# A transformer layer pair on one core: q and k spread piece by piece, other loads behind the first spreading, and another order at the end of the last batch

**Profile.** One profiled execution on the slowest core, in us unless ns is written; L12 is line 12 of the kernel. 1 busy time (PEld: TensorE's weight loads), 2 busy tenths in 40 slices (PEclk: granted clock), 3 DMA queues, 4 the chain that ended last, 5 costly groups with the idle time before them and its releaser, 6 DMA issues.

```text
span 524.7 us, 11407 instructions
## 1 busy us (share of the span) xinstructions
PE 474.2 (90%) x3784; PEld 347.5 (66%) x3784; DVE 362.3 (69%) x1553; ACT 265.3 (51%) x490; POOL 270.7 (52%) x513
## 2 busy tenths in 40 slices
PE   3992599889999999979999989999999999999766
PEld 1451277557766776768677877788778877676455
DVE  3662677678849998876965896859576866685233
ACT  5574086737752787635534546436444643164320
POOL 4688168727641785337434375358334643463330
PEclk9997599999999999999999999999999999999778
DMA  8929821540057006470325113430433041400101
GB/s 271 171 90 262 195 81 34 151 123 3 3 142 213 11 23 205 144 196 1 96 75 166 41 50 96 132 93 11 134 98 87 25 118 57 128 3 23 62 0 41
DMA packets 42850, 50.58 MB, mean 96 GB/s; under 512 B 6140, under 2 KB 31484, under 8 KB 42748
## 3 DMA queue, kind: packets, MB, share of 16 engines
q1 hardware_dynamic: 39432, 47.89, 32.8%
q10 hardware_dynamic: 3360, 1.97, 1.7%
HBM read 20.08 MB, written 4.19 MB: 46 GB/s over the span
## 4 chain that ended last, share of the span: by engine, by line
PE 61%; DVE 15%; DMA 8%; POOL 6%; ACT 5%; issue 4%; ACTq 1%; POOLq 0%; DVEq 0%
PE ps_mm L638 11%; PE ps_mm L639 10%; PE ps_mm L640 10%; PE ps_pv L747 8%; DVE masked L1154 5%; PE ps_st L721 4%; PE ps_s L703 3%; DMA xa<-x 3%; PE ps_tr L645 3%; PE ps_s L702 3%; DMA qt<-nmt 2%; DMA kt<-pieces_t 2%; PE ps_pv L645 2%; PE ps_st L723 2%; PE ps_mm L791 2%
## 5 line engine op out<-in xcount | busy, mean ns | idle before, releaser
L1154 DVE CUSTOM_DVE_ANT_0 masked<-ps_s,cbf 128x128 f32<-128x128 f32 (+1 forms) x512 | 153.0, 352 | 36.4 <-PE ps_s L703 35.4
L934 ACT ACTIVATE pt<-ps_st 128x768 f32<-128x768 f32 x128 | 103.5, 809 | 65.7 <-PE ps_st L723 48.0
L1055 POOL TENSOR_SCALAR_AFFINE_SELECT pt<-pt 128x512 f32<-128x512 f32 x128 | 82.7, 647 | 104.5 <-ACT pt L934 104.2
L702 PE MATMUL ps_s<-kt,qt 109*128 109x128 bf16 x256 | 54.4, 227 | 15.2 <-DMA kt<-pieces_t 12.5
L703 PE MATMUL ps_s<-kt,qt 109*128 109x256 bf16 x256 | 63.7, 280 | 0.0
L721 PE MATMUL ps_st<-qt,kt 112*128 112x256 bf16 x256 | 57.0, 276 | 5.6 <-DMA qt<-nmt 4.2
L747 PE MATMUL ps_pv<-pt,v 128*17 128x256 f32 (+1 forms) x1024 | 54.7, 331 | 4.7 <-DVE on L1171 2.6
L723 PE MATMUL ps_st<-qt,kt 112*128 112x128 bf16 x256 | 49.0, 218 | 0.0
L638 PE MATMUL ps_mm<-wq_h,xt_h 128*128 128x512 f32 x104 | 48.1, 462 | 0.2 <-issue 0.2
L702 PEld LDWEIGHTS ps_s<-kt,qt 109*128 109x128 bf16 x256 | 24.6, 98 | 35.6 <-issue 21.4
L943 ACT ACTIVATE ot<-ps_pv 128x256 f32<-128x256 f32 x64 | 24.4, 382 | 40.0 <-PE ps_pv L747 39.7
(11 more groups left out here) (134 smaller groups left out, 1160.0 us busy)
## 6 DMA issues: line engine op xcount, KB each, us to landing
qt<-pieces_t SPq DMA_DIRECT2D x96, 128.0 KB
kt<-pieces_t SPq DMA_DIRECT2D x84, 128.0 KB
stage<-wqkv SPq DMA_DIRECT2D x18, 256.0 KB, 3.9
xa<-x SPq DMA_DIRECT2D x4, 512.0 KB, 7.2
stage<-wout SPq DMA_DIRECT2D x8, 256.0 KB, 4.2
x<-x SPq DMA_DIRECT2D x4, 512.0 KB, 4.3
mid<-x SPq DMA_DIRECT2D x8, 256.0 KB, 2.5
xa<-mid SPq DMA_DIRECT2D x4, 512.0 KB, 4.3
```

Source lines behind the costliest of these rows:

```text
L702: pe.matmul(bank[:, 0:P], qt[0:PEAK, h, 0:P], kt[0:PEAK, h, 0:P], start=True, stop=True)
L934: nc.scalar.activation(pt[:, p % PT_RING, :, :], ps_st[:, :].rearrange("p (e f) -> p e f", e=2)[:, :, 0:SEQ + P], ACT.Exp, scale=HD ** -0. ...
L1055: nc.gpsimd.affine_select(out=w, in_=w, compare_op=ALU.is_ge, fill=0.0, base=0, pattern=[[0, 4], [1, P]], channel_multiplier=-1).then_inc( ...
L1154: ins = nc.vector.tensor_tensor_reduce(masked[:, h % 2, part], bank[:, part], cbf[:, 3 * P - keys:3 * P], 1.0, -3.0e38, ALU.add, ALU.max, ...
```

**Timings so far.**

| | before |
|---|---|
| median of 3 runs | 525.54 us (525.36 to 529.44) |
| profiled execution, its own time | 526.57 us |
| its span | 524.7 us |
| TensorE busy | 474.2 us (90%) |
| VectorE busy | 362.3 us (69%) |
| ScalarE busy | 265.3 us (51%) |
| GpSimd busy | 270.7 us (52%) |

**Task.**

```python
x = x + attn_a(layernorm(x), Wqkv, q_ln, k_ln, Wout)   # 32 heads of 16, causal, ALiBi; q, k normed over 512
x = x + ffn(layernorm(x), W_base, b_base, W_gate, A, B)
x = x + attn_b(layernorm(x), Wq, bq, Wk, bk, Wv, bv, Wo, bo)
x = x + ffn(layernorm(x), W_base, b_base, W_gate, A, B)

def attn(x):
    scores = einsum("bqhd,bkhd->bhqk", q, k) * HEAD_DIM ** -0.5   # + slopes * (k - q) in A, causal mask
    return softmax(scores) @ v @ Wout.T
def ffn(x):
    result = x @ W_base.T + b_base
    route_w = top2(softmax(x @ W_gate.T))                 # 8 experts
    return result + einsum(einsum(x, A) * route_w, B)     # rank 16 each
```

**Change tried.** The expansion is split in two steps for each half: the copies of the high piece wait for `piece_high` alone, and the copies of the mid and low pieces are each issued behind their own piece. `x2_load` of stage 0, `x_load` of stage 2, the load of the bias rows and the weight loads from the thirteenth on are ordered behind the first spreading. In the last stage (the last batch) the residual input is loaded into `xa` instead of `x2`, as soon as `xa` has been turned; the output product no longer waits for that load, only for the first 16 heads' output and for the last product of the stage before; and the base product of the first 128 tokens (`ffn`, t = 0) no longer waits for the gate product (`h`) of the second 128. The `SHIFT` table is replaced and gains two terms for the first and the last stage, and DMAs in the plan go in the order in which they became ready, so the order of work differs in all stages. Core of the diff:

```diff
+TRANSFER = dict(w_load=(0.8, 2.4), x_load=(1.5, 2.4), x2_load=(1.5, 2.4), y_store=(0.8, 1.8), row_load=(2.4, 2.4), spread_high=(1.4, 0.8),
+                spread_low=(1.4, 0.8), spread_high_k=(1.4, 0.8), spread_low_k=(1.4, 0.8))
...
-        add("w_load", (n,), "SP", 0.46, ([("x_load", 1)] if n == 3 * KC else []) +
+        add("w_load", (n,), "SP", 0.46, ([("x_load", 1), ("spread_low", 0, 1, 0), ("spread_low_k", 0, 1)] if n == 3 * KC else []) +
             [lows(n - STAGED)] +
             ([("qkv", 0, 1, (n - STAGED) // KC, KC - 1)] if n < 3 * KC + STAGED else []), landing=4.0)
...
+    add("row_load", (0,), "SP", 1.6, [("spread_low", 0, 1, 0)])
...
+            [("xt", b, 1), ("y_store", g - NB, 1)] + ([("piece_in", 3 * KC - 1)] if g == 1 else [("spread_low", 0, 1, 0)] if g == 2 else []), landing=4.0)
...
-                add(*(("expand", (g, n, u), "SP") if g or not u else ("expand_k", (g, n), "ACT")), 3.9, [("piece_low", g, 1 if a else n, u), ("st", b, PAIRS * (n + 1) - 1)], landing=2.5)
+                own = (g, n, u) if g or not u else (g, n)
+                queue = "SP" if g or not u else "ACT"
+                kind = "" if g or not u else "_k"
+                add("spread_high" + kind, own, queue, 1.95, [("piece_high", g, 1 if a else n, u),
+                                                             ("st", b, PAIRS * (n + 1) - 1)])
+                add("spread_low" + kind, own, queue, 1.95, [("piece_low", g, 1 if a else n, u), ("spread_high" + kind, *own)])
...
-        add("x2_load", (g,), "SP", 0.5, [("y_store", b, 1)] if g else [("turn", 0, 1, 1)], landing=4.0)
+        add("x2_load", (g,), "SP", 0.5, [("xt", g, 1)] if g == STAGES - 1 else [("y_store", b, 1)] if g else [("turn", 0, 1, 1), ("spread_low", 0, 1, 0)], landing=4.0)
...
-            first = [("at_low", g, 0 if ends else 1), ("x2_load", g)]
+            first, held = [("at_low", g, 0 if ends else 1)], [("x2_load", g)]
             if g % NB == 0:
                 first.append(lows((N_OUT if a else N_B + KC) - 1))
             if not a:
                 add("x2_bias", (g, t), "POOL", 1.28, [("x2_load", g)])
-                first.append(("x2_bias", g, t))
+                held.append(("x2_bias", g, t))
+            first += [("ffn", b, 1, KC)] if ends else held
...
-            add("wo_out", (g, t), "DVE", 0.69, [("wo", g, t, KC - 1)], give="products")
+            add("wo_out", (g, t), "DVE", 0.69, [("wo", g, t, KC - 1)] + held, give="products")
...
-                first = [("x2t_low", g, t), ("x2_plus", g, t), lows(N_LOW - 1), ("h", g, 1)]
+                first = [("x2t_low", g, t), lows(N_LOW - 1)] + ([] if ends else [("x2_plus", g, t)]) + ([] if ends and t == 0 else [("h", g, 1)])
...
-            add("ffn_out", (g, t), "DVE", 0.69, [("ffn", g, t, KC)], give="products")
+            add("ffn_out", (g, t), "DVE", 0.69, [("ffn", g, t, KC), ("x2_plus", g, t)], give="products")
...
+        def sums(g):
+
+            return xa if g == STAGES - 1 else x2
+
+        def x2_landed(g):
+
+            return (S["x2_last"], 16) if g == STAGES - 1 else (S["x2_in"], 16 * (g + 1))
...
+            def row_load(_):
+                for n in range(3):
+                    sp.dma_start(row[:, n, :], rows[n:n + 1, :].partition_broadcast(P)).then_inc(S["row_in"], 16)
...
-                if g:
+                if g == STAGES - 1:
+                    sp.wait_ge(S["xt_done"], v_tile(g, 1))
+                elif g:
                     sp.wait_ge(S["y_stored"], 16 * NT * g)
                 else:
                     sp.wait_ge(S["turned"], 2 * NT)
-                sp.dma_start(x2[:, :, :], source(g)).then_inc(S["x2_in"], 16)
+                sp.dma_start(sums(g)[:, :, :], source(g)).then_inc(x2_landed(g)[0], 16)
...
-                sp.dma_start(dst[first:first + P, :], x2[:, t, :]).then_inc(S["y_stored"], 16)
-
-            def expand(g, n, u):
-
-                sp.wait_ge(S["piece_low"], turn_no(g, NT - 1 if g < NB else n, u))
+                sp.dma_start(dst[first:first + P, :], sums(g)[:, t, :]).then_inc(S["y_stored"], 16)
+
+            def spread(g, n, u, low):
+
+                t = NT - 1 if g < NB else n
                 if g:
                     sp.wait_ge(S["st_done"], NP * (g - 1) + PAIRS * (n + 1))
-                heads = slice(WIDE * GH * n, WIDE * GH * (n + 1))
                 for r, piece in enumerate((PIECES_Q, PIECES_K)[u]):
-                    sp.dma_start((qt, kt)[u][r:FENCE:SLOTS, heads, :], pieces_t[:, u, piece, WIDE * n:WIDE * (n + 1), :])\
+                    if (piece > 0) == low:
+                        sp.wait_ge(S[("piece_high", "piece_mid", "piece_low")[piece]], turn_no(g, t, u))
+                        sp.dma_start((qt, kt)[u][r:FENCE:SLOTS, half(n), :],
+                                     pieces_t[:, u, piece, WIDE * n:WIDE * (n + 1), :]).then_inc(S[f"qk_in{n}"], 16)
+                if g == NB and u == 1 and low:
+                    sp.dma_start(kt[ALIBI:PEAK, half(n), :].bitcast(mybir.dt.uint16), c_none)\
                         .then_inc(S[f"qk_in{n}"], 16)
-                if g == NB and u == 1:
-                    sp.dma_start(kt[ALIBI:PEAK, heads, :].bitcast(mybir.dt.uint16), c_none)\
-                        .then_inc(S[f"qk_in{n}"], 16)
+
+            def spread_high(g, n, u):
+                spread(g, n, u, False)
+
+            def spread_low(g, n, u):
+                spread(g, n, u, True)
...
+            def spread_k(g, n, low):
+
                 for r, piece in enumerate(PIECES_K):
-                    act.dma_start(kt[r:FENCE:SLOTS, heads, :], pieces_t[:, 1, piece, WIDE * n:WIDE * (n + 1), :])\
-                        .then_inc(S[f"qk_in{n}"], 16)
+                    if (piece > 0) == low:
+                        act.wait_ge(S[("piece_high", "piece_mid", "piece_low")[piece]], turn_no(g, NT - 1, 1))
+                        act.dma_start(kt[r:FENCE:SLOTS, half(n), :],
+                                      pieces_t[:, 1, piece, WIDE * n:WIDE * (n + 1), :]).then_inc(S[f"qk_in{n}"], 16)
+
+            def spread_high_k(g, n):
+                spread_k(g, n, False)
+
+            def spread_low_k(g, n):
+                spread_k(g, n, True)
```

More of the change, by code:

```diff
@@ L57 @@
 TAKEN_BY = {"wo_out": "wo", "ffn_out": "ffn", "h_out": "h", "qkv_out": "qkv", "piece_rest": "qkv"}
+SINGLE = ("route_max", "route_exp", "route_rank", "route_weight", "hwt", "hwt_high", "hwt_low", "x_load", "x2_load")
 PRODUCTS = ("qkv", "wo", "ffn", "h")
 LOAD = dict(PE=1.5, DVE=1.5)
[L60 to L78, removed]
@@ new lines @@
+TRANSFER = dict(w_load=(0.8, 2.4), x_load=(1.5, 2.4), x2_load=(1.5, 2.4), y_store=(0.8, 1.8), row_load=(2.4, 2.4), spread_high=(1.4, 0.8),
+                spread_low=(1.4, 0.8), spread_high_k=(1.4, 0.8), spread_low_k=(1.4, 0.8))
+SHIFT = dict(at=(-53.6, 0, 28.8, 18.8), at_high=(-73.5, 0.37, 4.8, 24), at_low=(79.6, 0.07, 23.3, 0.1),
+             exp=(-75.7, 0, 0, -5.9), ffn=(13.2, 0.35, -4, 36.7), ffn_out=(165.7, 0.33, -0.4, 14.1),
+             h=(13.1, 0.4, -33, -21.6), h_out=(57.2, -2.14, 3.4, 5), hwt=(-226.6, 1.81, -7.3, -1.4),
+             hwt_high=(79.3, -0.62, 0, 4.9), hwt_low=(434.4, 0.46, -0, 0.4), lift=(-136, 0, 3.6, -15.7),
+             ln1_norm=(448, 0.89, -2.6, -0.4), ln1_power=(276.1, 0, -23.7, -43.8), ln1_stats=(336, 0, 10.5, -3.9),
+             ln2_norm=(-41, 0.37, 3.4, 7.1), ln2_power=(-9.8, -0.66, -33), ln2_stats=(-136.7, -0.47, 0, -2.7),
+             mask=(-5.4, 0.18, 13.8, 7.5), o_copy=(-0.6, 0.5, 0, 4.1), o_norm=(101.4, -0.63, -3.7, 1),
+             o_turn=(-168, 1.82, -0.1, -4.6), peak_copy=(764.9, 0.7, 2.2, -10.1),
+             peak_pieces=(-21.6, -0.69, 6.9, 28.9), peak_rows=(100.2, 0.53, 22.5, -6.7),
+             peak_turn=(-209.4, 0.64, 18.7, 0.5), piece_high=(-248.6, 0, 3.1, 36),
+             piece_low=(-19.2, 1.15, 0, -5.8), piece_mid=(249.7, 0.51, -4.9, 29.2),
+             piece_rest=(-255.6, 0, -1.2, 2.4), pv=(9.1, 0.53, -4.6, -5.8), qk_norm=(436, 0.18, -0.1, -0.9),
+             qk_power=(-16.5, -0.84, -14.7), qkv=(3, -0.06, -1.8, 0.1), qkv_out=(63.7, -0.12, -0.9, 6.3),
+             route_exp=(-454.4, -0.74, 0, -21.6), route_max=(50.5, -0.69, 33.4, 4.4),
+             route_rank=(-394.5, -0.06, -1.6, -6.3), route_weight=(-388, 0, 0.1, -32.7), row_load=(-122,),
+             s=(-3.1, 0.46, 14.2, 1.5), s_max=(-336.8, 0, 4, -3.9), small_constants=(57.8,),
+             spread_high=(83.5, 0, -19.1, -4.7), spread_high_k=(-148.3, 0.01, -13.6, 12),
+             spread_low=(-4.2, 0, -6.4, -31.9), spread_low_k=(-45, -0.55, -7.9), st=(-28.1, 3.37, 29, 3.2),
+             turn=(-71.4, 0, -16.1, 34), w_high=(-413.5,), w_load=(53.1, -0.07), w_low=(137.3, -2.4),
+             w_low_pool=(-2.9, -0.9), wo=(-16.6, -0.08, 10.5, 4.1), wo_out=(18, 1.2, 2.4, -0.3),
+             x2_bias=(-134.5, 0.68, 1.6, 12.7), x2_load=(64, 0.35, 5.3, 3.9), x2_plus=(-67.9, 0, 0.4, -19.9),
+             x2t=(-60.8, 0.37, 6.1, -62.2), x2t_high=(293.6, 1.15, 10.4, 10.6), x2t_low=(-208.7, 0.6, -13.8, 4.2),
```

(66 more changed lines are left out.)

**Effect.** Run time went up by 1.8%.

The changed kernel takes 533.61 us (median of 4 runs, 531.17 to 536.41) against 525.45 us (median of 4 runs of the kernel before, 521.59 to 529.44): the ratio is 1.0179, interval 1.0135 to 1.0222, so it is about 8 us slower. The profiled execution took 534.72 us, its span is 532.9 us.

The account below looks back on a forecast made before the run. The prediction took TensorE, busy nine tenths of the span, as the bound, with time to be had in its idle stretches. Its sum was 525.5 - 8 - 1 - 0.5 = 516 us, range 511.5 to 521.0 us.

Parts of the forecast that it names:

- The first scores start some 9.5 us sooner: At the start, k's last copy lands earlier, so first scores begin near 46 to 47 us instead of 56.42 us.
- TensorE, busy afterwards, should hand it on to the end: After the start, TensorE has no slack, so the net 8 us won there should last to the kernel's end.
- Weight splitting pushed into busy time: 1.5 us: At the start, weight splitting that filled the idle stretch moves into busy time; 1.5 us of the gain taken back.
- The new order in the middle stages counts as 0, with a spread of 3 us: In the middle stages, the new order of work neither wins nor loses: 0, give or take 3 us.
- The base product fills the gap before the gate: 0.5 us won: In the last stage, the base product fills 1.47 us before the second gate product; routing still follows, so 0.5 us won.
- the output product: 1 us won: In the last stage, the output product's first half runs earlier, its second still waits for the last heads; about 1 us.
- The way to the slower side: Late-loaded weights split late, stage 0's output product waits, middle order loses more than start wins: about 529 us; chance 0.03.

**Why the prediction was wrong.**

The prediction was 516.0 us, 511.5 to 521.0; measured were 533.61 us against 525.45 us. It saw rightly that TensorE's largest idle stretch lies at the start, took the wrong piece for the one that ends it, and left out the new order.

The main cause is the new order of work, not the split copies and not the weight splits. With the copies waiting piece by piece on the old order the kernel took 522.27 us against 523.49 us, no difference. With the low parts of nine weight pieces cut to one column, the new order took 532.13 us and the old one 523.11 us, still 9.0 us apart. The order loses in several places. By matmul work done (an estimate from the traces, each kind of matmul counted at its usual distance from the next in the kernel before) the changed kernel was 3.4 us ahead at 80 us and 0.3 us ahead at 105 us, 4.1 us behind at 110 us and 5.2 us behind at 480 us; the rest of the 8.2 us is lost at the end. The largest of these steps, 4.4 us from 105 to 110 us, is the boundary from the first batch's attention to the second's. Each of the four other kernels that have the new order there loses 3.8 to 4.7 us in it; the three that keep the old order there lose nothing. No run puts this stretch alone right, so that part rests on the traces.

Step by step:

- "The first scores start some 9.5 us sooner." They started at 52.86 us instead of 56.42 us, 3.56 us. The term was mis-sized in both halves. The reckoning began at the low piece written at 38.64 us and had the last copy leave at 41 to 42 us. That piece is q's; k's low piece was written at 42.08 us in the kernel before and at 41.52 us in the changed one, and k's last copy left at 44.28 us, behind three copies for the second 16 heads on ScalarE's queue. It then took 8.44 us to land, not 4 to 5 us. Loads on SyncE's queue wait for q's copies to be issued, not for k's to land, and began at 41.97 us; in 45 to 56.4 us the DMA engines moved 305 GB/s (241 before), copies and loads together. The Trainium skill, page "DMA: Bandwidth & Descriptors", section "Queues, rings and completion order", says that each DMA engine takes turns between the queues it has work for. This trace agrees: what stood behind q's copies in one queue still ran beside k's in the other, and the bias rows issued from 41.97 us landed by 50.3 us, before k's last copy (52.72 us). No run kept the loads back until k had landed, so how much of the 8.44 us they cost stays open.

- "TensorE, busy afterwards, should hand it on to the end." This is the step that failed. TensorE was not busy afterwards. From 80 to 110 us it worked for 22.98 us of 30, against 27.05 us before, while GpSimd had weight splits, masks and pieces to do one behind the other (busy for 25.70 us of the 30, before 21.23 us), and by 105 us the lead was 0.3 us. Then came the boundary. In the new order the last pieces of stage 1 are made on GpSimd behind masks 10, 12 and 13 of stage 0, the first batch (104.32 us, before 92.01 us), the last copy of k that its first scores need landed at 111.53 us (before 102.47 us), and the first score of stage 1 stands behind the last turn of stage 0's attention output. So the scores started 7.2 us after the second score pass of stage 0 had ended, instead of 3.5 us ahead of its end. TensorE waited 2.54, 0.48 and 0.63 us for the last heads with nothing between, and fell to the lower clock for about 10 us (granted 0.74 from 104 to 124 us, before 1.00), which costs at most some 5 us of full speed. Putting only these scores late in the old kernel, with its pieces and copies on time, took it from 522.85 to 535.44 us, but mostly by waits of its own behind 118 us, up to where it was 0.2 us behind. So late scores alone are not the cause; late pieces, the waits for the last heads and the clock come with them.

- "Weight splitting pushed into busy time: 1.5 us." This does not show. With nine low parts cut to one column the changed kernel gained 1.5 us (533.61 to 532.13 us) and the old one 2.3 us (525.44 to 523.11 us): the splits cost about as much where they stood before. Moving the splits ahead of the first scores did not bring the scores of stage 1 forward against the second score pass either (7.2 us behind).

- "The new order in the middle stages counts as 0, with a spread of 3 us." This was a guess over all eight stages and could not be read from the rows. The losses do not add up, either. With the old order up to 114 us and the new one behind it the kernel took 532.72 us against 522.85 us: 9.9 us, about 3 us of them at the end and most of the rest in stages 1 and 2. Why these stages lose when they follow the old start was not taken apart. With the new order up to about 121 us and the old one behind it the kernel took 531.13 us against 523.49 us, and by the count of matmuls most of the loss lies at the seam of the two orders (0.9 us behind at 118 us, 6.9 us at 122 us), so it does not price the new start.

- "The base product fills the gap before the gate: 0.5 us won", "the output product: 1 us won". The end lost instead. From the last turn of the attention output to the last product it took 27.6 us before (494.00 to 521.6) and 30.7 us after (499.09 to 529.8). The output product won 0.2 us at most: its first two steps ran early, and TensorE then stood idle for 1.41 us where they had been, so that the first turn of the next norm came 8.91 us behind that last turn, before 9.08 us. The base product filled 1.47 us, and took away what had filled the routing: TensorE stood idle for 3.51 us, and the second base product waited for a bank that the first holds until the low-rank part is added. With the gate product put back first the kernel took 530.41 us, 3.2 us less.

- The way to the slower side was named (late splits, 529 us, 3 in 100), with the wrong mechanism and far too small a chance. With a new rank table the order of every engine was new, and that risk was not priced.

**What to carry to other kernels.**

When a change redraws the order of a statically planned kernel, ask what fills the tail of each stage, and check on every engine that it still stands there and that its inputs still come in time: here the masks of the tail, the pieces of the next stage and their copies had all moved. A head start at the front is worth only what the busiest engine can keep through the next stage. Before you size a wait, find out which of two like transfers ends it. An order pieced together from two plans can lose at the seam, so read its trace before you read its total. To fill one gap with a product, look first at which later gap it filled, and which bank it will hold. A load is "behind" a transfer only if it waits for it: behind it on one queue is beside it for another queue.

**What was not expected of the hardware.**

A few waits in a row were enough for the lower clock. In the changed kernel TensorE was at 2.4 GHz from 64 us until 108 us; after idle times of 0.23 us and 2.54 us the score and output products ran at half speed for about 10 us, although it was busy for 8.76 of the 10.4 us from 108.0 to 118.4 us. Not every such row is enough: in the old kernel with stage 1's scores put late, idle times of 1.09, 0.51 and 0.62 us at the same place left the granted clock at 1.00 up to 124 us, and it fell only in the next group, of 1.52, 0.57 and 1.62 us. The Trainium skill, page "TensorE: Matmul & The Clock Gate", section "Part 1: The HAM clock gate", says that the array runs at 1.2 or 2.4 GHz by how busy it has lately been; this trace agrees on the fall (a chain step of the output product takes 0.43 us there and 0.23 us in the fast stretches).

Copies on ScalarE's queue occupy its order: twelve of them took from 38.90 to 47.65 us, and the norms of the next stage stood between and behind them.
